# Graph 1's attention weights by DMA transposes in f16 halves, and its scores from Q and K in place, in a two-graph attention and graph-mixing kernel

## The edit

For graph 1 the float turns of the attention weights are gone. ScalarE converts the weights to an f16 high half, VectorE or GpSimd subtracts it to leave the low half, and one DMA transpose of 128 x 1024 f16 (256 KB) puts both halves, turned, into the ring that held the float weights. V is split into f16 halves too (`vs`), and a `pv` step becomes three f16 products for each float one. The scores of graph 1 are taken as those of graph 0, straight from the split Q and K; the stores to DRAM and the packs are gone. Graph 0 keeps its float turns, which are now pieces (`tu`) of the slot table. The banks of PSUM that don't hold scores form one pool of four, in place of two for turns and two to four for the rest, and each piece takes the bank that is free first. The slots and lags of all pieces are new. `h16` moves into the space of the attention's weights. Cut to its core:

```diff
-PER = {"h1": T, "qk": 2 * C, "v": T, "pv": STEPS, "ot": STEPS, "xt": LAYERS * T, "u": LAYERS * T,
+PER = {"h1": T, "qk": 2 * C, "v": T, "tu": UNITS, "pv": STEPS, "ot": STEPS, "xt": LAYERS * T, "u": LAYERS * T,
+CROSSED["steps"] = {(1, k) for k in range(STEPS)}
+SCORE_BANKS, SIDE_BANKS = (0, 1, 4, 5), (2, 3, 6, 7)
 AHEAD = 2
...
+put("tu", 0, 0.82, 2.11, 5.71, 5.71, 6.63, 6.63, 6.63, 8.63, 9.27, 9.27, 12.2, 12.2, 14.44, 14.96, 17.53,
+    17.53, 17.64, 18.19, 20.79, 20.83, 23.08, 24.09, 24.78, 24.78, 26.71, 26.71, 27.58, 27.58, 29.59, 31.4,
+    33.17, 33.17, 34.69, 34.69, 34.69, 36.52, 38.67, 38.67, 40.44, 40.99, 43.23, 44.15, 44.55, 44.55, 45.48,
+    47.09, 47.09, 47.09)
...
+put("tu", 1, 48.35, 48.35, 50.24, 52.1, 52.1, 53.11, 53.72, 53.8, 56.46, 57.18, 58.02, 58.02, 60.67, 60.67,
+    63.09, 63.09, 64.91, 64.96, 66.01, 68.7, 68.83, 68.83, 68.83, 72.94, 72.94, 72.94, 72.94, 76.7, 76.73,
+    78.01, 78.38, 79.96, 80.62, 80.62, 81.14, 84.4, 84.52, 86.82, 86.92, 86.92, 89.84, 89.92, 89.92, 90.16,
+    93.69, 96.2, 96.32, 100.41)
...
-        table[w] = (bank, last[bank])
-        last[bank], r = w, r + 1
...
+            tail = True
+            ring |= {b: "scores" for b in SCORE_BANKS}
+        bank = min(ring, key=lambda x: (free_from(ring[x]), x))
+        table[w] = (bank, ring[bank])
+        ring[bank] = w
     return table
...
+def free_from(before):
+    if before is None:
+        return -100000
+    return 100 * B * UNITS if before == "scores" else SLOTS[before] + round(100 * HELD[before[0]])
...
+POOL_LOWS = {(b, n) for b in range(B) for n in range(UNITS) if n % 2 == 0}
...
         w16 = sb("w16", [P, 3 + MATS * LAYERS, C, 2, D], F16)
-        q_pack = sb("q_pack", [COPIES * HD, PACK_RING * G, N], F16)
-        k_pack = sb("k_pack", [COPIES * HD, PACK_RING * G, N], F16)
+        qk_next = sb("qk_next", [P, C - 1, 2, 2, N], F16)
+        nat = sb("nat", [P, NAT_RING, 2 * N], F16)
...
                 return qk_split[:, w, :, :]
+            if b == 1:
+                return qk_next[:, m - 1, w, :, :]
             return wt[:, w, 0:2, :] if m == 1 else wt[:, w, 2:4, :]
...
+        def pt_split(i, n):
+            return pt[:, (UNITS * i + n) % PT_RING, :].bitcast(F16)
+        def natural(kind, b, k):
+            return nat[:, NATURAL[kind, b, k][0], :]
...
+                elif kind == "tu":
+                    pe.wait_ge(exped, UNITS * b + k + 1)
+                    last = turn(dst, lambda j: sp[:, (UNITS * b + k) % SP_RING, nodes(j)], range(T))
+                elif kind == "pv" and (b, k) in CROSSED["steps"]:
+                    m = k // T
+                    for g in range(G):
+                        wait_crossed(pe, "tu", b, G * k + g)
+                    pe.wait_ge(v_lo, T * sum(split_graph(i) for i in range(b + 1)))
+                    for c in range(T):
+                        for a, bb in SPLITS:
+                            for g in range(G):
+                                last = nc.tensor.matmul(dst[HD * g:HD * g + HD, 0:P],
+                                                        v16[:, c, a, P * m + HD * g:P * m + HD * g + HD],
+                                                        pt_split(b, G * k + g)[:, N * bb + P * c:N * bb + P * c + P],
+                                                        start=(c == 0 and a == bb), stop=(c == T - 1 and a == 1),
+                                                        tile_position=(0, HD * g))
                 elif kind == "pv":
                     m = k // T
                     wait_taken(pe, b, G * k + G - 1)
...
-            def group_scores(n):
+            def group_scores(i, n):
                 m, t = n // (G * T), n // G % T
                 if t == 0:
-                    pe.wait_ge(emptied["qk"], 2 * m + 2)
-                if n:
-                    pe.wait_ge(masked, n)
+                    pe.wait_ge(emptied["qk"], PER["qk"] * i + 2 * m + 2)
+                if UNITS * i + n:
+                    pe.wait_ge(masked, UNITS * i + n)
                 for a, bb in SPLITS:
                     for g in range(G):
                         rows_g = slice(HD * g, HD * g + HD)
-                        last = nc.tensor.matmul(ps[:, WIDE_BANKS[g], :], split_of(0, 2 * m)[rows_g, a, nodes(t)],
-                                                split_of(0, 2 * m + 1)[rows_g, bb, :], start=(a == bb), stop=(a == 1),
+                        last = nc.tensor.matmul(ps[:, SCORE_BANKS[g], :], split_of(i, 2 * m)[rows_g, a, nodes(t)],
+                                                split_of(i, 2 * m + 1)[rows_g, bb, :], start=(a == bb), stop=(a == 1),
                                                 tile_position=(HD * g, 0))
                         if a == 1:
                             last.then_inc(scored, 1)
-            def scores(n):
-                m, t, g = n // (G * T), n // G % T, n % G
-                if n % (G * T) == 0:
-                    for w in range(2):
-                        wait_packed(pe, 1, w, m)
-                pe.wait_ge(masked, UNITS + n - len(SCORE_BANKS) + 1)
-                h = G * (m % PACK_RING) + g
-                nc.tensor.matmul(ps[:, SCORE_BANKS[n % len(SCORE_BANKS)], :], q_pack[:, h, nodes(t)], k_pack[:, h, :],
-                                 start=True, stop=True).then_inc(scored, 1)
-            def turn_probs(i, n):
-                pe.wait_ge(exped, UNITS * i + n + 1)
-                if n >= 2:
-                    wait_taken(pe, i, n - 2)
-                elif i:
-                    wait_taken(pe, i - 1, UNITS + n - 2)
-                turn(ps[:, TURN_BANKS[n % 2], :], lambda j: sp[:, (UNITS * i + n) % SP_RING, nodes(j)],
-                     range(T)).then_inc(p_turned, 1)
             def warm(count):
...
-                if 0 <= n + AHEAD < UNITS and (n + AHEAD) % G == 0:
-                    group_scores(n + AHEAD)
-                elif UNITS <= n + AHEAD < B * UNITS:
-                    scores(n + AHEAD - UNITS)
-                for s in ORDER["pe"].get((n, False), ()):
-                    piece(*s)
-                if 0 <= n - 1 < B * UNITS:
-                    turn_probs(*divmod(n - 1, UNITS))
-                for s in ORDER["pe"].get((n, True), ()):
-                    piece(*s)
+                if 0 <= n + AHEAD < B * UNITS and (n + AHEAD) % G == 0:
+                    group_scores(*divmod(n + AHEAD, UNITS))
+                for late in range(2):
+                    for s in ORDER["pe"].get((n, bool(late)), ()):
+                        piece(*s)
...
+                if kind == "tu" and is_crossed(kind, b, k):
+                    act.wait_ge(exped, UNITS * b + k + 1)
+                    wait_natural(act, kind, b, k)
+                    nc.scalar.activation(natural(kind, b, k)[:, 0:N], sp[:, (UNITS * b + k) % SP_RING, :],
+                                         ACT.Copy).then_inc(nat_hi["tu"], 1)
...
+                elif kind == "vs" and split_graph(b):
+                    act.wait_ge(emptied["v"], T * b + k + 1)
+                    nc.scalar.activation(v16[:, k, 0, :], v_nat[:, k, :], ACT.Copy).then_inc(v_hi, 1)
...
+                src = bank_of(kind, b, k) if kind in PER and not is_crossed(kind, b, k) else None
+                if kind == "tu" and is_crossed(kind, b, k):
+                    if (b, k) not in POOL_LOWS:
+                        dve.wait_ge(nat_hi["tu"], crossed_to("tu", b, k))
+                        nc.vector.tensor_tensor(natural(kind, b, k)[:, N:], sp[:, (UNITS * b + k) % SP_RING, :],
+                                                natural(kind, b, k)[:, 0:N], ALU.subtract).then_inc(sp_split[0], 1)
+                elif kind == "tu" and taken_by_vector(b, k):
+                    dve.wait_ge(filled["tu"], turned_to("tu", b, k))
...
+                elif kind == "tu" and is_crossed(kind, b, k) and (b, k) in POOL_LOWS:
+                    pool.wait_ge(nat_hi["tu"], crossed_to("tu", b, k))
+                    nc.gpsimd.tensor_tensor(natural(kind, b, k)[:, N:], sp[:, (UNITS * b + k) % SP_RING, :],
+                                            natural(kind, b, k)[:, 0:N], ALU.subtract).then_inc(sp_split[1], 1)
+                elif kind == "vs" and split_graph(b):
+                    pool.wait_ge(v_hi, T * sum(split_graph(i) for i in range(b)) + k + 1)
+                    nc.gpsimd.tensor_tensor(v16[:, k, 1, :], v_nat[:, k, :], v16[:, k, 0, :], ALU.subtract).then_inc(
+                        v_lo, 1)
+                elif kind == "wd" and (b, k) in POOL_BLOCKS:
...
-            def spill(b, k):
-                sp_q.wait_ge(emptied["qk"], PER["qk"] * b + k + 1)
-                sp_q.dma_start(heads[b, k], split_of(b, k)).then_inc(spilled[b][k % 2][k // 2], 16)
...
-                w, m = k % 2, k // 2
-                sp_q.wait_ge(spilled[b][w][m], 16)
-                if m >= PACK_RING:
-                    sp_q.wait_ge(scored, UNITS + G * T * (m - PACK_RING + 1))
-                to = G * (m % PACK_RING)
```

(166 more changed lines are left out.)

232 lines of the change are left out of this document (119 added, 113 removed), and 15 rows, old and new, of the table LAGS.

## What the kernel has to compute

```
x: (16, 512, 384) f32, adj: (16, 512, 512) f32
h = relu(layernorm(x))
q, k, v = h @ Wq + bq, h @ Wk + bk, h @ Wv + bv           # 12 heads of 32
s = q k^T / sqrt(32) + beta * adj;  s = where(adj > 0, s, -9e15)
x = x + softmax(s) @ v                                    # graph attention
h = relu(layernorm(x))
for layer in range(2):                                    # graph mixing
    a    = softmax(h h^T / sqrt(384)) * adj;  a = a / (sum(a) + 1e-10)
    hl, hs, hr = h @ Wl^T + bl, h @ Ws^T + bs, h @ Wr^T + br
    ctx  = (a above the diagonal) @ hl + diag(a) * hs + (a below) @ hr
    h    = relu(layernorm(ctx) * g + b)
x = x + h
```

## Where the time went without the edit

| | before |
|---|---|
| time, median of 2 runs | 305.47 us (305.4 to 305.53) |
| the profiled execution's own time | 306.04 us |
| its span on the slowest core | 304.3 us (the others 300.8 to 303.3) |
| TensorE products, busy | 286.5 us, 94%, 2579 instructions |
| TensorE weight loads, busy | 189.7 us, 62% |
| VectorE, busy | 248.0 us, 81% |
| ScalarE, busy | 181.0 us, 59% |
| GpSimd, busy | 143.5 us, 47% |
| DMA | 13795 packets, 20.00 MB |
| chain that ended last, by engine | TensorE 71%, VectorE 10%, GpSimd 10%, DMA 4%, issue 3% |

### Its profile

One profiled execution on the slowest core, in us unless ns is written; L12 is line 12 of the kernel. 1 busy time (PEld: TensorE's weight loads), 2 busy tenths in 40 slices (PEclk: granted clock), 3 DMA queues, 4 the chain that ended last, 5 costly groups with the idle time before them and its releaser, 6 DMA issues.

```text
span 304.3 us, 7264 instructions; the slowest of 8 cores (300.8 to 304.3 us)
## 1 busy us (share of the span) xinstructions
PE 286.5 (94%) x2579; PEld 189.7 (62%) x2579; DVE 248.0 (81%) x686; ACT 181.0 (59%) x433; POOL 143.5 (47%) x190
## 2 busy tenths in 40 slices
PE   6979999999999999999999999999989989999990
PEld 2635666656676775767777676776755656666650
DVE  2769899977879885798989798879776799958796
ACT  1335999899897882669457594965533351216510
POOL 4399980470594666235214114625486023631563
PEclk9999999999999999999999999999999999999998
DMA  6891010037427970050000000030100000000002
GB/s 148 255 322 37 4 48 31 33 90 227 144 86 202 302 182 0 3 138 2 3 0 2 0 3 3 0 140 0 54 27 29 0 2 0 0 3 1 2 0 103
DMA packets 13795, 20.00 MB, mean 66 GB/s; under 512 B 1344, under 2 KB 10816, under 8 KB 13632
## 3 DMA queue, kind: packets, MB, share of 16 engines
q1 hardware_dynamic: 12608, 18.09, 19.8%
q10 hardware_dynamic: 1152, 1.45, 1.6%
HBM read 16.39 MB, written 3.15 MB: 64 GB/s over the span
## 4 chain that ended last, share of the span: by engine, by line
PE 71%; DVE 10%; POOL 10%; DMA 4%; issue 3%; ACT 1%; SPq 1%; DVEq 0%; POOLq 0%
PE ps L449 24%; PE ps L455 18%; PE ps L534 11%; PE ps L494 6%; PE ps L507 6%; DMA u_sb<-in_weights 4%; PE ps L562 3%; POOL hs L970 3%; PE ps L549 2%; POOL maskb L976 2%; POOL ln_rs L944 1%; DVE ln_st L763 1%; PE ps L500 1%; DVE u_sb L852 1%; POOL maskb L973 1%
## 5 line engine op out<-in xcount | busy, mean ns | idle before, releaser
L449 PE MATMUL ps<-w,ht 128*128 128x384 f16 x432 | 75.9, 326 | 0.1
L603 ACT ACTIVATE sp<-sp,neg_max 128x512 f32<-128x512 f32 x96 | 69.0, 720 | 6.3 <-DVE neg_max L722 6.1
L722 DVE CUSTOM_DVE_ANT_0 sp<-ps,maskb 128x512 f32<-128x512 f32 x96 | 64.4, 685 | 8.1 <-PE ps L549 4.7
L615 ACT ACTIVATE pt<-ps 128x512 f32<-128x512 f32 x81 | 47.9, 592 | 18.2 <-PE ps L455 16.8
L449 PEld LDWEIGHTS ps<-w,ht 128*128 128x128 f16 x432 | 42.0, 98 | 25.9 <-DVE ht L813 0.5
L455 PE MATMUL ps<-ident,sp 128*128 128x128 f32 x384 | 57.3, 276 | 0.7 <-issue 0.5
L455 PEld LDWEIGHTS ps<-ident,sp 128*128 128x128 f32 x384 | 44.5, 141 | 13.1 <-issue 6.8
L990 POOL TENSOR_TENSOR h<-hf,h 128x384 f16<-128x384 f32 x32 | 30.0, 946 | 46.3 <-ACT h L678 46.2
L1003 POOL TENSOR_TENSOR x_res<-x_res,o_n 128x128 f32<-128x128 f32 x24 | 11.6, 489 | 49.3 <-DVE o_n L842 49.2
L534 PE MATMUL ps<-h,wt 128*128 128x384 f16 x144 | 26.7, 326 | 0.0
L449 PE MATMUL ps<-h_t,w 128*128 128x512 f16 (+1 forms) x135 | 25.2, 337 | 0.0
(11 more groups left out here) (94 smaller groups left out, 492.8 us busy)
## 6 DMA issues: line engine op xcount, KB each, us to landing
u_sb<-in_weights SPq DMA_DIRECT2D x4, 576.0 KB, 7.7
adj_mix<-in_adj SPq DMA_DIRECT2D x2, 1024.0 KB, 6.0
row_t<-in_rows SPq DMA_DIRECT2D x1, 1920.0 KB, 16.4
adj_mix<-in_weights SPq DMA_DIRECT2D x3, 576.0 KB, 5.5
q_pack<-heads SPq DMA_DIRECT2D x12, 128.0 KB, 3.6
k_pack<-heads SPq DMA_DIRECT2D x12, 128.0 KB, 3.4
out<-x_res SPq DMA_DIRECT2D x8, 192.0 KB, 1.9
maskb<-in_adj SPq DMA_DIRECT2D x4, 256.0 KB, 9.2
```

The lines of the kernel that those rows point to most:

```text
L449: last = nc.tensor.matmul(dst, left(c, a), right(c, b), start=(n == 0), stop=(n == len(terms) - 1))
L603: nc.scalar.activation(sp[:, r, :], sp[:, r, :], ACT.Exp, bias=neg_max[:, n:n + 1], scale=-1.0, accum_out=z_att[:, n:n + 1]).then_inc(expe ...
L615: nc.scalar.activation(pt[:, (UNITS * i + n) % PT_RING, :], ps[:, TURN_BANKS[n % 2], :], ACT.Copy).then_inc(pt_ready[0], 1)
L722: nc.vector.tensor_tensor_reduce(sp[:, r, :], ps[:, bank, :], maskb[:, t, :], -SCORE_SCALE, BIG, ALU.add, ALU.min, neg_max[:, n:n + 1]).th ...
```

## Expected

TensorE was taken to bound the kernel; -28.6 - 8.3 + 12.4 gave it 24.5 us less. With VectorE nearly full, somewhat under half, 11 us, was counted, giving 294.5 us, range 285 to 306.

## On the chip

The edit cost 2.3% of the run time.

| | before | after |
|---|---|---|
| time, median | 305.38 us (10 runs) | 311.97 us (11 runs) |
| ratio | | 1.023, 95% interval 1.020 to 1.027 |
| profiled execution: its time, span of its slowest core | 306.04, 304.3 us | 311.71, 310.0 us |
| TensorE products, busy | 286.5 us | 268.2 us |
| VectorE, busy | 248.0 us | 281.0 us |

The kernel became 2.3% slower.

What follows compares the result with a forecast made beforehand.

Steps and rivals of the forecast that it cites:

- What bounds the kernel: Graph 1's attention beside graph 0's layers: TensorE busy 20.00 of 20.00 us, VectorE next with 16.97, GpSimd 9.30.
- TensorE's relief: Graph 1's attention: turns -28.6 us, scores -8.3, weighted sums +12.4, so TensorE has 24.5 us less.
- the weighted sum in f16: Graph 1's weighted sums: 12.6 us as float products, then 1,152 f16 products of 128 columns, about 25 us.
- VectorE's load: Stretch of 120 us: 24 low halves add 16.4 us, three copies save 2; work goes from 102 to 116 us.
- GpSimd has room for its 24: Graph 1's attention: GpSimd, busy 9.30 of 20.00 us, has room for its 24 low halves.
- The tail keeps its length: Tail of graph 1's second layer, where every engine waits on the next: its length was to stay unchanged.
- The rival named: 48 transposes on one queue: at 3 us each, 144 us against 120, about 325 us; slower by over 2%: 0.12.

## Looking back

### Why the prediction was wrong

The forecast was 294.5 us, 11 us faster; measured were 312.0 us against 305.4, 2.3% slower. The main cause is the price of the 48 low halves of graph 1's attention weights on VectorE and GpSimd: with them left out, and all transposes, products and orders kept, the changed kernel takes 293.5 us, so they cost 18.5 us and turn a gain of 11.6 us into a loss. That 293.5 us is close to the forecast 294.5 is chance: the forecast had the low halves in it. Which part of the 11.6 us comes from the turns, which from the scores and which from the new order was not tried.

**What bounds the kernel.** Said: TensorE, with VectorE next at 17 of 20 us busy. This was right for the kernel before. After the change VectorE is the fuller one: between 100 and 200 us TensorE's products fell from 99.9 to 83.3 us busy, VectorE rose from 84.3 to 97.3.

**TensorE's relief.** Said: 24.5 us, added up from rows of groups. By the same rows it is 42 us (turns 31.8, scores 8.3, weighted sums 2.1), but the engine's busy time fell by 18.3 us only, and by 21.5 with the low halves left out: groups overlap, and their rows add up to 332.9 us before where the engine was busy for 286.5. So the sum of rows was not a measure of the engine's time. A term of it was also mis-sized: the weighted sum in f16, set at 20 to 30 us for 1,152 products. It is 576 products, 10.5 us, as each float product stands twice in the list. The two errors went opposite ways, and neither made the loss, since TensorE was no longer the full engine.

**VectorE's load: the step that failed.** Said: 24 passes of 685 ns less three copies, 14 us more, which the stretch holds in its room; waiting for GpSimd was put at nothing. Measured: 33.0 us more (248.0 to 281.0), of which 30.2 go with the 48 low halves, as VectorE is busy for 250.8 us without them. The price of one unhindered pass was right: the median is 684 ns with all low halves on VectorE and 687 with GpSimd's left out. But the 24 passes took 24.1 us (1016 ns each, 657 at the least), and passes that were there before grew by about 17 us: the scaling by adjacency by 3.9, the first normalising pass 3.5, the division 2.9, the small division term 4.4, the normalising pass of the residual 1.9. All of these work from SBUF (the second normalising pass does too and stayed at 624 ns, right behind the first); the pass that takes its scores from PSUM stayed at 684 ns. They grow where they run beside a pass of GpSimd: with GpSimd's 24 low passes left out VectorE did the same instructions in 12.4 us less.

The low passes are not all of it. With all 48 left out the same five groups are still 8.4 us longer than before the change (the scaling at 847 ns instead of 693, the small division term at 364 instead of 204). There they meet GpSimd's passes that make the low halves of the mixing layers' own values, which the kernel had before too, but at other times: the table of slots is new. So about half of the growth of the old passes comes with the low halves, and the rest with what else is new, which fits the order but was not tried by itself.

The Trainium skill states how the two engines hold each other up on "SBUF — State Buffer", section "SBUF: two separate sides": VectorE and GpSimd share a pair of ports under an exclusive lock, which one instruction holds to its end; an operation of VectorE in a mode that uses both ports, or one with two SBUF inputs while GpSimd's operation reads SBUF, waits if GpSimd's has started first. The trace agrees: a normalising pass that began under a GpSimd pass took 1.56 us, against 0.60 before the change, and ended 0.4 us behind it. The same section says that DMAs and engines have separate ports. That agrees as well: with all low halves on VectorE and 48 transposes in flight its median pass was 684 ns.

**"GpSimd has room for its 24".** Room was there (143.5 us busy of 304), but the room was not free: its 24 passes cost 5.1 us of the kernel even with none on VectorE, and 9.5 us with VectorE's 24 there. Moving all of them to one engine is no way out: 320.9 us with all on VectorE, 315.2 us with all on GpSimd.

**"The tail keeps its length".** It did not. From the last addition of attention to the end, core 5 takes 76.4 us before and 80.0 us after, and 80.0 us also without the low halves. So attention gained nothing on that core (it ends at 225.2 and at 225.6 us), and what comes behind it added 3.6 us. The stretch on core 5 before the change, after it, and with all low halves left out (TensorE's products, weight loads, VectorE, ScalarE, GpSimd, granted clock):

```profile
225.20:301.60 76.40, 66.09 (x429) 41.61 (x427) 61.37 (x172) 24.28 (x52) 30.78 (x44) 0.98 0.04 14
```

```profile
225.60:305.60 80.00, 66.21 (x431) 41.78 (x429) 67.86 (x175) 25.05 (x54) 32.09 (x45) 0.96 0.04 13
```

```profile
206.10:286.10 80.00, 66.22 (x431) 41.79 (x429) 67.87 (x175) 25.06 (x54) 32.11 (x45) 0.98 0.04 14
```

TensorE has the same work there; VectorE is busy for 6.5 us more. Its scaling by adjacency takes 920 ns instead of 684 and its first normalising pass 712 instead of 596, with low halves of the weights or without. This fits the new order, which sets VectorE's passes beside GpSimd's; that it is what lengthens the stretch was not tried by itself.

**The clock.** Not in the forecast. In the profiled execution before, every core's mean granted clock was 0.993 or more, and it was at full level (2.4 GHz) until the last 5 us. After, cores 0, 3 and 5, at 0.988 to 0.989, span 305.6 to 306.4 us, and core 2, at 0.974, spans 310.0 us. Core 2 was at half level (1.2 GHz) around 165 us and again around 290 us; its products had been busy for 10.8 of the 13.6 us before the first of these stretches and for 4.7 of the 6.4 us before the second. Core 3 had much the same holes (11.3 and 4.0 us busy) and stayed at full level, so the holes alone don't settle it. Over all executions, cores of the changed kernel that kept 0.993 or 0.994 took 304.9 to 307.7 us, median 306.5, where the cores of the profiled execution before took 300.8 to 304.3, median 301.8. So of the 6.6 us in the metric some 4 to 5 are there without loss of clock, and the rest fits the clock of the slowest cores. No run isolates this part.

**The rival named.** Said: slower if one transpose held the queue for 3 us. The sign came out, the mechanism did not: a transpose took 1.28 us of the queue (median) and 3.3 us to land, and all 48 fit in a kernel of 293.5 us.

### What to carry to other kernels

Work taken from a full engine is worth only what the next engine leaves: at 84% busy, VectorE had no cheap room for 24 more passes, and each cost the kernel 0.4 us alone and more beside GpSimd's. Count passes of VectorE that read two operands in SBUF, and GpSimd's passes in the same stretch, as users of one resource: a new pass has the price of its row only while the other engine is out of its way. A new order can cost the same waits with no new work at all, so look at the length of old passes too, as VectorE's busy time holds its waits for GpSimd. A quick test before such an exchange is to leave the added pass out and see what it costs.

### What was not expected of the hardware

- A pass of VectorE over a single element per partition took 204 ns in the mean before and 480 after: a short operation can wait as long as a long one while a pass of GpSimd runs.
- 48 DMA transposes of 128 x 1024 f16 ran beside the kernel at 1.28 us of queue each without slowing VectorE's passes: with all 48 low halves on VectorE their median was 684 ns.
- 576 products of 128 x 32 weights and 128 columns in f16, four side by side, took 10.5 us busy, 18 ns each.
